# Two-layer cross-attention: half-precision projections, 96-row score matmuls with DMA-stacked parts, keys and values renewed by DMAs

## What was changed

Queries, turned activations and all weights of the projections are split into two float16 parts instead of float32r; the weights and what they make are carried 16 times larger, and divided by 16 later. The scores of one head become one matmul with a contraction of 96 rows: the queries are stacked as (high, low, high) and the keys as (high, high, low). SyncE's DMAs build these stacks: eight DMAs for each `qa` or `qb` item of a block, and 64 at the start for the keys. `k_now` and `v_now` of a block are renewed by one DMA each instead of ScalarE's copies. SyncE's list of loads, keeps and stores is laid out by steps anew.

```diff
-    RENEWALS = GH + 1
+    STACK = 3 * HD
+    STACKED = 2 * GH * 32
...
-        w_q0 = [sb(f"w_q0_{i}", [P, KC, D], F32R) for i in range(2)]
+        w_q0 = [sb(f"w_q0_{i}", [P, KC, D], F16) for i in range(2)]
...
-        k_now = [sb(f"k_now{l}", [P, 2, H // GH, GK], F16) for l in range(2)]
+        k_now = [sb(f"k_now{l}", [P, H, C], F16) for l in range(2)]
...
-        xT = [sb(f"xT{i}", [P, KC, ROWS], F32R) for i in range(2)]
-        cT = [sb(f"cT{i}", [P, KC, ROWS], F32R) for i in range(2)]
+        xT = [sb(f"xT{i}", [P, KC, ROWS], F16) for i in range(2)]
+        cT = [sb(f"cT{i}", [P, KC, ROWS], F16) for i in range(2)]
...
+        q_stack = [sb(f"q_stack{l}", [P, H, ROWS], F16) for l in range(2)]
...
+            def stack_keys(q):
+                for g in range(KC):
+                    sp.wait_ge(s_khigh, KC * q + g + 1)
+                    sp.wait_ge(s_klow, KC * q + g + 1)
+                    for j in range(GH):
+                        src = kst[LAYERS[q]][j * HD:(j + 1) * HD, :, g, :]
+                        dst = k_all[LAYERS[q]][:, GH * g + j, :, :].rearrange("p b c -> p (b c)")
+                        sp.dma_start(dst[0:2 * HD], src[:, HI:HI + 1, :].to_broadcast([HD, 2, BC]))\
+                          .then_inc(s_kplace[LAYERS[q]], 16)
+                        sp.dma_start(dst[2 * HD:3 * HD], src[:, LO, :]).then_inc(s_kplace[LAYERS[q]], 16)
+
-            sp.wait_ge(s_clear, 9)
+            sp.wait_ge(s_clear, 7)
+            stack_keys(0)
             raw(4)
             place(0)
+            stack_keys(1)
             raw(5)
             place(1)
...
+            def stack_queries(m, layer, u):
+                item = item_at(*step_before(m, layer, u), 1)
+                if item is None or item[0] not in bias_col:
+                    return
+                kind, g, b = item
+                l = 0 if kind == "qa" else 1
+                sp.wait_ge(s_low, MISC.done(kind, g, b))
...
+                for j in range(GH):
+                    src = q_halves[l][j * HD:(j + 1) * HD, :, g, :]
+                    dst = q_stack[l][:, GH * g + j, :]
+                    sp.dma_start(dst[0:2 * HD], src).then_inc(s_qstack[l][g // 2], 16)
+                    sp.dma_start(dst[2 * HD:3 * HD], src[:, HI, :]).then_inc(s_qstack[l][g // 2], 16)
+
+            def renew_keys(l, b):
...
+                if exists(b - 1):
+                    sp.wait_ge(s_scores, unit(l, b - 1, UNITS - 1))
...
+                sp.dma_start(k_now[l][0:STACK], src).then_inc(s_know[l], 16)
+
+            def renew_values(l, b):
...
+                sp.dma_start(v_now[l][:], src).then_inc(s_vnow[l], 16)
+
             def round_(m):
...
+                for layer in range(2):
+                    for u in range(UNITS):
+                        stack_queries(m, layer, u)
+                        if (layer, u) == (0, 0):
+                            store(m - 2, 0)
+                            renew_keys(1, m - 1)
+                        elif (layer, u) == (0, 1):
+                            renew_values(1, m - 1)
+                        elif (layer, u) == (0, 3):
+                            keep(m + 1, 0)
+                        elif (layer, u) == (0, 4):
+                            store(m - 2, 1)
+                        elif (layer, u) == (0, 5):
+                            keep(m + 1, 1)
+                        elif (layer, u) == (0, 6):
+                            store(m - 2, 2)
+                            load(m + 2, 0)
+                        elif (layer, u) == (0, 7):
+                            store(m - 2, 3)
+                            load(m + 2, 1)
+                            keep(m + 1, 2)
+                        elif (layer, u) == (1, 0):
+                            renew_keys(0, m + 1)
+                            load(m + 2, 2)
+                        elif (layer, u) == (1, 1):
+                            renew_values(0, m + 1)
+                            keep(m + 1, 3)
+                            load(m + 2, 3)
...
                 if u < 2:
-                    pe.wait_ge(s_low, MISC.done("qb" if layer else "qa", 2 * u + 1, b))
+                    pe.wait_ge(s_qstack[layer][u], b * STACKED + STACKED)
                     if u == 0:
-                        pe.wait_ge(s_kv[layer], b * RENEWALS + GH)
+                        pe.wait_ge(s_know[layer], b * 16 + 16)
...
                 for g in range(2):
-                    for r, (i, j) in enumerate(((HI, HI), (HI, LO), (LO, HI))):
-                        mm = pe.matmul(scores[:, half, g, 0:GK], q[i][:, 2 * half + g, t * P:(t + 1) * P],
-                                       k_now[layer][:, j, 2 * half + g, :], start=(r == 0), stop=(r == 2))
+                    for j in range(GH):
+                        h = GH * (2 * half + g) + j
+                        mm = pe.matmul(scores[:, half, g, j * C:(j + 1) * C],
+                                       q_stack[layer][0:STACK, h, t * P:(t + 1) * P], k_now[layer][0:STACK, h, :],
+                                       start=True, stop=True)
...
+                if kind in bias_col and exists(b - 1):
+                    act.wait_ge(s_qstack[0 if kind == "qa" else 1][t // 2], b * STACKED)
...
-            def renew_kv(layer, b, part):
...
-                if part < GH:
-                    r = slice(part * HD, (part + 1) * HD)
-                    act.activation(k_now[layer][r, :, :, part * C:(part + 1) * C], src[r], ACT.Copy)\
-                       .then_inc(s_kv[layer], 1)
-                else:
-                    act.activation(v_now[layer][:], src, ACT.Copy).then_inc(s_kv[layer], 1)
...
-                act.activation(p, p, ACT.Exp).then_inc(s_exp, 1)
+                act.activation(p, p, ACT.Exp, scale=DOWN16).then_inc(s_exp, 1)
...
-                    dve.tensor_tensor(zc[:, t, :], bank_of(kind, t, b), x1b[:, t, :], ALU.add).then_inc(s_low, 1)
+                    dve.scalar_tensor_tensor(zc[:, t, :], bank_of(kind, t, b), DOWN16, x1b[:, t, :], ALU.mult,
+                                             ALU.add).then_inc(s_low, 1)
...
-                    dve.tensor_tensor(dst, src, high.bitcast(F32), ALU.subtract).then_inc(s_low, 1)
+                    dve.tensor_tensor(dst, src, high, ALU.subtract).then_inc(s_low, 1)
```

More of the change, by code:

```diff
@@ L24 @@
 F32 = mybir.dt.float32
-F32R = mybir.dt.float32r
 F16 = mybir.dt.float16
@@ L76, in build @@
     EPS = 1e-5
+    UP16 = 16.0
+    DOWN16 = 1.0 / UP16
     SCALE = 1.0 / float(np.sqrt(np.float32(HD)))
@@ L214, in build @@
         ones = sb("ones", [P, P])
-        w_q0 = [sb(f"w_q0_{i}", [P, KC, D], F32R) for i in range(2)]
-        w_q1 = [sb(f"w_q1_{i}", [P, KC, D], F32R) for i in range(2)]
-        w_o = [sb(f"w_o_{i}", [P, KC, D], F32R) for i in range(2)]
-        k_all = [sb(f"k_all{l}", [P, B, 2, H // GH, C], F16) for l in range(2)]
+        w_q0 = [sb(f"w_q0_{i}", [P, KC, D], F16) for i in range(2)]
+        w_q1 = [sb(f"w_q1_{i}", [P, KC, D], F16) for i in range(2)]
+        w_o = [sb(f"w_o_{i}", [P, KC, D], F16) for i in range(2)]
+        k_all = [sb(f"k_all{l}", [P, H, B, C], F16) for l in range(2)]
         v_all = [sb(f"v_all{l}", [P, B, 2, 2 * SLOTS, VW], F16) for l in range(2)]
-        k_now = [sb(f"k_now{l}", [P, 2, H // GH, GK], F16) for l in range(2)]
+        k_now = [sb(f"k_now{l}", [P, H, C], F16) for l in range(2)]
         v_now = [sb(f"v_now{l}", [P, 2, 2 * SLOTS, VW], F16) for l in range(2)]
@@ L231, in build @@
         x1b = sb("x1b", [P, TILES, D])
-        xT = [sb(f"xT{i}", [P, KC, ROWS], F32R) for i in range(2)]
-        cT = [sb(f"cT{i}", [P, KC, ROWS], F32R) for i in range(2)]
+        xT = [sb(f"xT{i}", [P, KC, ROWS], F16) for i in range(2)]
+        cT = [sb(f"cT{i}", [P, KC, ROWS], F16) for i in range(2)]
         staging = B * 2 * H * VW
         q_all = sb("q_all", [P, 2 * KC * ROWS + max(2 * KC * ROWS, staging)], F16)
+        q_stack = [sb(f"q_stack{l}", [P, H, ROWS], F16) for l in range(2)]
+        q_halves = [q_all[:, 2 * l * KC * ROWS:2 * (l + 1) * KC * ROWS].rearrange("p (i k r) -> p i k r", i=2, k=KC)
+                    for l in range(2)]
         qT = [[q_all[:, (2 * l + i) * KC * ROWS:(2 * l + i + 1) * KC * ROWS].rearrange("p (k r) -> p k r", k=KC)
@@ L282, in build @@
         s_fin = sem("result_steps")
-        s_kv = [sem(f"kv_now_ready{l}") for l in range(2)]
+        s_know = [sem(f"keys_now_ready{l}") for l in range(2)]
+        s_vnow = [sem(f"values_now_ready{l}") for l in range(2)]
+        s_qstack = [[sem(f"queries_stacked{l}{half}") for half in range(2)] for l in range(2)]
         s_ctx = sem("context_loaded")
@@ L308, in build @@
         s_place = sem("values_placed")
+        s_kplace = [sem(f"keys_stacked{l}") for l in range(2)]
         s_crs = sem("context_rstd_steps")
@@ L324, in build @@
         bv_bc = sb("bv_bc", [P, D])
+        kst = [q_stack[1].rearrange("p h r -> p (h r)")[:, l * 2 * KC * BC:(l + 1) * 2 * KC * BC]
```

(75 more changed lines are left out.)

## What the kernel has to compute

```python
# layer 0
xn, fn = layernorm(x, gamma_x, beta_x), layernorm(ctx, gamma_f, beta_f)
q, k, v = heads(xn @ Wq), heads(fn @ Wk), heads(fn @ Wv)
x = x + softmax(q k^T / sqrt(32)) v
# layer 1
q, k, v = heads(x @ Wq1.T + bq), heads(ctx @ Wk1.T + bk), heads(ctx @ Wv1.T + bv)
z = (softmax(q k^T / sqrt(32)) v) @ W_o.T + b_o + x
return layernorm(z) * ln_gamma + ln_beta
```

## Baseline

| | |
|---|---|
| Time, median of 3 | 1290.0 us (1289.39 to 1291.47) |
| Span of the profiled execution | 1289.3 us |
| TensorE matmul, busy | 1191.2 us (92%) |
| TensorE weight load, busy | 983.4 us (76%) |
| VectorE, busy | 1083.5 us (84%) |
| ScalarE, busy | 788.4 us (61%) |
| GpSimd, busy | 481.4 us (37%) |
| Share of the 16 DMA engines, all of q1 | 15.0% |
| Chain that ended last | PE 68%, DVE 17%, issue 7%, ACT 3%, DMA queue of SP 2%, DMA 2% |

### One profiled run, no edit

The page is one execution under the profiler, slowest core; times in us unless marked ns, Lnnn a source line. Parts: engine busy times, 40 slices in busy tenths (PEclk is TensorE's granted clock), DMA queues, the critical chain, the costliest instruction groups (busy, mean ns, idle before and its releaser), DMA issues.

```text
span 1289.3 us, 29725 instructions
## 1 busy us (share of the span) xinstructions
PE 1191.2 (92%) x9968; PEld 983.4 (76%) x9968; DVE 1083.5 (84%) x2371; ACT 788.4 (61%) x1407; POOL 481.4 (37%) x783
## 2 busy tenths in 40 slices
PE   5877899999999999999999999999999999999796
PEld 4656688787787878788787888788787878788674
DVE  5757888888888888888888888888888888888875
ACT  3345665757566666667566666766666666665542
POOL 5202313525262433526252433525252342515242
PEclk9979999999999999999999999999999999999998
DMA  6343010202011020202011020202011020100001
GB/s 211 70 92 125 22 53 18 83 9 81 16 50 39 24 73 16 81 8 73 24 41 49 24 73 8 89 8 73 16 41 56 16 81 9 59 9 26 9 17 42
DMA packets 53620, 61.88 MB, mean 48 GB/s; under 512 B 24085, under 2 KB 24597, under 8 KB 53577
## 3 DMA queue, kind: packets, MB, share of 16 engines
q1 hardware_dynamic: 53577, 61.31, 15.0%
HBM read 26.44 MB, written 16.78 MB: 34 GB/s over the span
## 4 chain that ended last, share of the span: by engine, by line
PE 68%; DVE 17%; issue 7%; ACT 3%; SPq 2%; DMA 2%; DVEq 0%; POOL 0%; POOLq 0%; ACTq 0%
PE misc L597 27%; PE misc L705 14%; PE scores L725 10%; PE turned L735 7%; PE heads_out L753 6%; DVE xT L1089 4%; DVE probT L1124 3%; DVE top L1109 3%; PE scores L691 3%; SPq L394 2%; DVE prob L1117 2%; ACT q_all L864 1%; DVE x L1146 1%; DMA xin<-xnew 1%; DVE rden L1132 1%
## 5 line engine op out<-in xcount | busy, mean ns | idle before, releaser
L597 PE MATMUL misc<-xT,w_q 128*128 128x512 f32 x1476 | 388.9, 408 | 11.3 <-DVE xT L1089 9.9
L597 PEld LDWEIGHTS misc<-xT,w_q 128*128 128x128 f32 x1476 | 268.7, 189 | 72.7 <-DVE xT L1089 14.7
L725 PE MATMUL scores<-k_now,q_all 128*128 128x308 f16 x1536 | 246.2, 297 | 23.5 <-DVE xT L1089 17.3
L907 ACT ACTIVATE probT<-turned 128x384 f16<-128x384 f32 (+1 forms) x512 | 194.3, 434 | 119.0 <-PE turned L735 118.6
L1124 DVE TENSOR_TENSOR probT<-turned,probT 128x384 f16<-128x384 f32 (+1 forms) x512 | 235.9, 461 | 4.1 <-ACT probT L907 4.0
L902 ACT ACTIVATE prob<-prob 128x616 f32<-128x616 f32 x256 | 184.9, 722 | 51.5 <-DVE prob L1117 51.0
L1117 DVE TENSOR_TENSOR prob<-scores,top 128x616 f32<-128x616 f32 x256 | 203.4, 795 | 12.4
L735 PE MATMUL turned<-ident,prob 128*128 128x128 f32 x1280 | 185.1, 276 | 25.0 <-DVE probT L1124 21.2
L705 PE MATMUL misc<-w_o,cT 128*128 128x512 f32 x756 | 201.8, 410 | 0.1
L1109 DVE TENSOR_REDUCE top<-scores 128x8 f32<-128x616 f32 x256 | 199.8, 781 | 1.2 <-PE scores L725 1.1
L735 PEld LDWEIGHTS turned<-ident,prob 128*128 128x128 f32 x1280 | 151.8, 141 | 60.3 <-DVE probT L1124 17.1
(11 more groups left out here) (117 smaller groups left out, 1402.8 us busy)
## 6 DMA issues: line engine op xcount, KB each, us to landing
xnew<-x SPq DMA_DIRECT2D x64, 256.0 KB, 2.7
xin<-xnew SPq DMA_DIRECT2D x64, 256.0 KB, 2.7
result<-zc SPq DMA_DIRECT2D x64, 256.0 KB, 2.0
x1b<-w_turned SPq DMA_DIRECT2D x2, 1024.0 KB, 8.6
x<-w_turned SPq DMA_DIRECT2D x1, 1024.0 KB, 6.7
x<-wk SPq DMA_DIRECT2D x1, 1024.0 KB, 8.2
x1b<-wv SPq DMA_DIRECT2D x1, 1024.0 KB, 5.3
x<-wq SPq DMA_DIRECT2D x1, 1024.0 KB, 5.4
```

The costliest lines, as they stand in the source:

```text
L597: mm = pe.matmul(dst, w[a][:, k, g * P:(g + 1) * P], act[b][:, k, :], start=(n == 0), stop=(n == 3 * KC - 1))
L725: mm = pe.matmul(scores[:, half, g, 0:GK], q[i][:, 2 * half + g, t * P:(t + 1) * P], k_now[layer][:, j, 2 * half + g, :], start=(r == 0), ...
L907: act.activation(probT[HI][u % 2][:, a:z], turned[:, part, 0:z - a], ACT.Copy).then_inc(s_phigh, 1)
```

## Timing with the edit

The kernel now needs 19.9% more time.

The changed kernel takes 1545.97 us (median of 4 runs, 1544.62 to 1547.43), against 1289.7 us before: a ratio of 1.1988, 95% interval 1.1971 to 1.2005. The change makes the kernel 20% slower.

What follows compares the result with a forecast made beforehand. VectorE was to bound a round at 64 us; with 4.5 idle and 1 for other waits, 69.5, 2.5 less than before. That saves 40 us over 16 blocks, less 10 exposed ahead: net 30, 1260 us, range 1200 to 1308.

Steps and rivals of the forecast that it cites:

- counter-case: SyncE's queue: stacks take 7 us or more each, a round 73 us or more, time about 1318 us; chance of slower 0.23.
- Eight issues: SyncE's stacking DMAs of one query item: 3.3 us to issue, stacked queries ready 5 us after their low part.
- One wait of 4 to 5 us per round: Layer 1 of a round: VectorE expected to idle 4 to 5 us while the chain through the stacks runs.
- The chain for layer 1: Low part of qb1 through both stacks to second scores: about 16 us, against some 10 between VectorE's ends.
- A round without waits: Steady round: VectorE's 64 us as the bound, with 1 us for other waits, before the 4.5 us idle at layer 1.
- Ahead of the rounds: Start of the kernel: 64 more issues delay the values' DMAs, 10 us exposed.
- The projections gain nothing: TensorE's projection matmuls: 0.48 ns per column, half precision or not, so no time saved.
- The scores: TensorE's scores of a unit: eight matmuls of 77 columns take about 0.38 us for 0.95, freeing 9 us per round.

## Looking back

### Why the prediction was wrong

The main cause of the 256 us: every item of queries (512 rows of 128 channels, for one layer) is stacked by eight DMAs that are issued one after the other in SyncE's only queue, 0.64 us each, and TensorE's next scores, and ScalarE behind a store in that queue, wait for them. With the queries stacked for the first block alone (the later blocks reuse them) the kernel took 1287.3 us, 259 less than the changed one. With the same DMAs issued from two queues it took 1405.6, 140 less: the line of issues, not the bytes, is the larger part.

- **The prediction's sum was 1260 us, 30 faster, in a range of 1200 to 1308; measured were 1546.** Its mechanism was right in kind: stacked queries that come too late for layer 1. Its counter-case named the cause as well (stacks "behind other transfers and waits in the same queue"), but put it at 1318 us. The sizes failed, in the terms below, that of the waits in a round above all.
- **Eight issues were put at 3.3 us, an estimate below the 0.47 us that one issue had taken in the kernel before.** They took 5.1: 0.64 us from one to the next, whether 32 or 64 rows were moved. From the end of the low part of `qb3`, the last of the four items of a block's layer-1 queries, on VectorE (750.64 us) to the scores that need it (757.05) it was 6.4 us, not 5.
- **One wait of 4 to 5 us per round was counted; there were three on TensorE, of 4.3, 2.6 and 10.8 us.** (A round is layer 0 of one block and layer 1 of the block before.) The price of stacking, from the round without it (68.3 us) to that of the change (85.3), was 17.0 us per round. The wait of 4.3 us, for layer 0's queries, was not counted at all. The chain for layer 1 (the low part of `qb1`, its stack, the first scores, `qb3`, its stack, the second scores) was put at 16 us and took 21.9 (735.12 to 757.05). Beside the longer stacks, it left out what else the queue holds. The stack of `qb2` stands between the other two, and a store of the result behind that one. ScalarE's normalising waits for the store, and `qb3`'s high part, next in ScalarE's order, was taken 4.5 us after its projection was done. With two stores moved ahead of the stacks the kernel took 1504.5 us, 41 less. In that trace the queue, busy with `qb2`'s stack, a load and a store, then let `qb3`'s stack start only 1.8 us after its low part, which keeps the gain from being larger.
- **A round without waits was put at 65 us, from VectorE's 64 busy; without the stacks of later blocks it took 68.3,** VectorE still idle for 4.4 of it. That term was 3 us short. The round of the kernel before, put at 72, was 73.1. So the rest of the change did pay, with 4.8 us per round.
- **Ahead of the rounds 10 us were counted; it was 58.** Leaving out the 64 key stacks brought the first weighing of values 23 us forward, from 153.5 us to 130.4. The kernel before had it at 95.6. In the 35 us that remain, TensorE waits 28.8 and 9.5 us for the first block's query stacks, which the prediction had not counted there at all: their 32 issues take 20.9 us, and they start 15 us after the queries are ready, behind the other transfers of the start.
- **"The projections gain nothing" was wrong.** I had laid a line of 0.48 ns per column through half-precision matmuls of 79 and 308 columns and found the float32r one of 512 on it. With half-precision projections alone the kernel took 1249.6 us, a ratio of 0.969. TensorE's busy time in a round falls by 2.6 us, from 70.7 to 68.1 over 144 matmuls, 18 ns each. The weight loads differ (kernel before, then half precision alone; mean ns of one behind the busy time):

```profile
L597 PEld LDWEIGHTS misc<-xT,w_q 128*128 128x128 f32 x1476 | 268.7, 189 | 72.7 <-DVE xT L1089 14.7
```

```profile
L599 PEld LDWEIGHTS misc<-xT,w_q 128*128 128x128 f16 x1476 | 143.1, 98 | 160.7 <-DVE xT L1095 14.7 <-issue 2.0 <-DVE q_all L1092 1.7
```

  A load takes 98 ns for 189. The Trainium skill, in "TensorE: Matmul & The Clock Gate", section "Weight-path perf modes", says that fast weight load is on for 128 weights whose type is not FP32, at about twice the rate; these two rows agree, if float32r, the f32 of the first row, counts as FP32. Whether the shorter load or the type of the streamed operand makes the 18 ns, no run divides. Three points on a line across two types of operand did not show that the type costs nothing.
- **The scores were sized well:** eight matmuls take 0.46 us, I said 0.38, in place of 0.95.

What is left open: with two queues a round still takes 8.6 us more than without stacks. Four issues and a landing of 2 us still stand between the low part and the scores, and TensorE's clock is lower after the longer waits; the runs don't divide that remainder. The stores' 41 us and the issues' 140 overlap and must not be added.

### What to carry to other kernels

Here a transfer's price on the critical path was mostly its place in the issuing queue, more than its bytes or its landing. So count the issues between the data and the last DMA of the group, times the issue time that the trace shows, and add all that stands in that queue ahead of it. Then ask who waits for what stands behind it, since a store that nobody seemed to need can hold up an engine that reuses its buffer. Where a change is a bundle, price each part for itself: here half precision alone gave 3%, and the stacking cost several times that.

### What the runs showed of the hardware that I had not expected

The issue time of a stacking DMA did not depend on its size: 0.59 us busy and 0.64 from one to the next, for 64 KB and 32 KB of queries and for the smaller stacks of keys (38.5 and 19.2 KB). The store of a 256 KB tile took less, 0.35 us. Of DMAs from several engines, the Trainium skill, "DMA: Bandwidth & Descriptors", section "Issuing engines are not separate DMA queues", says that they share the 16 DMA engines and save only the time to initiate them, usually small beside the DMA itself. With the same stacks issued from two queues, a DMA landed no sooner (2.2 and 2.0 us, for 2.1 and 1.9 from one), which agrees with the first half. But the initiation was not small here: that of eight in a row (5.1 us) is longer than a landing (2.1), and dividing it was worth 140 us.

TensorE's granted clock fell after two of a round's three waits, those of 4.3 and 10.8 us. Over the stretches of the changed kernel right after the 4.3 us wait, before the 10.8 us wait, right after it, and 5 us on (columns: us, then busy time with instructions of TensorE, its weight loads, VectorE, ScalarE and GpSimd, granted clock, share of the DMA engines, GB/s):

```profile
708.00:712.00 4.00, 3.99 (x41) 3.94 (x42) 2.54 (x4) 1.71 (x4) 0.00 (x0) 0.50 0.52 125
735.00:741.00 6.00, 3.87 (x33) 2.36 (x32) 5.45 (x15) 4.65 (x8) 5.69 (x9) 1.00 0.25 64
...
757.00:761.50 4.50, 4.45 (x44) 4.39 (x45) 3.71 (x8) 2.56 (x5) 0.00 (x0) 0.54 0.87 232
762.20:767.00 4.80, 3.88 (x40) 2.45 (x39) 4.74 (x12) 2.00 (x5) 1.50 (x3) 1.00 0.37 144
```

At 0.54 the engine runs at the lower of its two levels (1.2 GHz) nearly all the time, and the turning of a unit's probabilities takes 1.27 us where it took 0.71 at 2.4 GHz. So a wait can make the work after it slower too: TensorE is busy 65.6 us in a round of the changed kernel, and 62.8 us with the same matmuls where no later block is stacked. The wait of 2.6 us left the clock at 1.00 in this kernel. With the two stores moved ahead, a wait of the same 2.6 us was followed in most rounds by a projection at 0.61; why, the runs don't show.
